# Mamba and expert block on eight cores: bound step, checks, last pair, store, warm matmuls and GpSimd's pause rearranged

### Which function is being tuned?

```python
h = _layernorm(x) * (1 + ca) + sa
x = x + ga * mamba(h)          # conv of 4 taps, silu, softplus delta, scan over 16 states, gate, out_proj
h = _layernorm(x) * (1 + cb) + sb
logits = h @ router_w.T        # 16 experts, 4 groups, 2 groups kept, 4 experts kept
g = einsum('td,edf->etf', h, gate_w); u = einsum('td,edf->etf', h, up_w)
y = einsum('etf,efd->etd', silu(g) * u, down_w)
routed = einsum('etd,te->td', y, combine)
x = x + gb * (routed + silu(h @ sh_gate_w) * (h @ sh_up_w) @ sh_down_w)
```

### Which lines change?

- `bound_u` goes from behind `t_direct` to behind the near half's delta.
- `check_own` goes from behind the sixth `raw` to the end of the scan stage; `check_decays` from behind the seventh `raw` to ahead of it.
- GpSimd waits, ahead of the third of its six pieces, for the norm's low half.
- The last pair's second unit gets bank 0 for its down product, and its first unit has a semaphore of its own.
- The output is multiplied in one operation and stored in one transfer.
- The branch hints of SyncE and GpSimd go.
- `WARM` goes from 6, 2, 2, 2, 8 to 6, 3, 2, 4, 5.

```diff
--- before.py
+++ after.py
@@ -111,7 +111,7 @@
         return [buffer[:, int(end - w):int(end)] for w, end in zip(widths, ends)]
 
     x_all, mask_all = dram("x", [P, PADDED]), dram("mask", [P, PADDED])
-    out = nc.dram_tensor("out", [OWN, DM], F32, kind="ExternalOutput").ap().rearrange("(s p) d -> s p d", p=P)
+    out = nc.dram_tensor("out", [OWN, DM], F32, kind="ExternalOutput").ap().rearrange("(s p) d -> p s d", p=P)
 
     with ctx:
 
@@ -245,7 +245,7 @@
         router = sem("router")
         g_ps, u_ps, sg_ready, raw_ready = sem("g_ps"), sem("u_ps"), sem("sg_ready"), sem("raw_ready")
         down_ps, weighed_ready, routed_ready, acc_ready = sem("down_ps"), sem("weighed_ready"), sem("routed_ready"), sem("acc_ready")
-        unrouted_ready, summed, all_summed = sem("unrouted_ready"), sem("summed"), sem("all_summed")
+        unrouted_ready, summed, all_summed, last_half = sem("unrouted_ready"), sem("summed"), sem("all_summed"), sem("last_half")
         out_ready, out_done = sem("out_ready"), sem("out_done")
 
         ACT_LOADS = [(cvec[:, 0:2], "cvec"), (w_mod01, "w_mod01")]
@@ -262,6 +262,10 @@
         def unit(q):
             return 2 * q
 
+        def down_bank(q, i):
+
+            return bank[0] if q == PAIRS - 1 and i == 1 else ps_down[(q - 1) % DOWN]
+
         def flat(ap):
             return ap.rearrange("p m l -> p (m l)")
 
@@ -275,7 +279,7 @@
         def start_run(engine, r):
 
             if r == 1:
-                engine.wait_ge(out_done, SUB * 16)
+                engine.wait_ge(out_done, 16)
             else:
                 engine.wait_ge(run_done, r - 1)
 
@@ -284,7 +288,9 @@
             name = engine.engine.name
             engine.wait_ge(flag_ready, 1)
             failed = engine.value_load(flag[0:1, 0:1])
-            engine.br_cond(failed == 0, on_true=f"end_{name}", on_false=f"general_{name}").branch_hint(ahead)
+            over = engine.br_cond(failed == 0, on_true=f"end_{name}", on_false=f"general_{name}")
+            if ahead is not None:
+                over.branch_hint(ahead)
             with nc.body(f"general_{name}", valid_engines=[engine.engine]):
                 for r in range(1, CHUNKS + 1):
                     run(r)
@@ -299,9 +305,8 @@
                     sp.dma_start(dst[:], sources[name]).then_inc(done, 16)
 
                 def store(t):
-                    for s in range(SUB):
-                        sp.wait_ge(out_ready, t * SUB + s + 1)
-                        sp.dma_start(out[s], out_sb[:, s]).then_inc(out_done, 16)
+                    sp.wait_ge(out_ready, t + 1)
+                    sp.dma_start(out, out_sb[:]).then_inc(out_done, 16)
 
                 def run(r):
                     start_run(sp, r)
@@ -310,7 +315,7 @@
                     sp.dma_start(mask[:], mask_all[:, at:at + TOK]).then_inc(all_in, 16)
                     if r == CHUNKS:
                         store(1)
-                        sp.wait_ge(out_done, 2 * SUB * 16)
+                        sp.wait_ge(out_done, 32)
 
                 at = (CHUNKS - 1) * VALID
                 sp.dma_start(x[:, COLS[FAR]], x_all[:, at:at + OWN]).then_inc(x_in[FAR], 16)
@@ -323,10 +328,9 @@
                 load(w_gate, "w_gate", w_big[0])
                 load(w_up, "w_up", w_big[1])
                 load(w_down, "w_down", w_big[2])
-                ahead = sp.mark_branch_hint_location()
                 store(0)
-                general_path(sp, run, ahead)
-                sp.wait_ge(out_done, SUB * 16)
+                general_path(sp, run, None)
+                sp.wait_ge(out_done, 16)
 
             @block.tensor
             def _(pe):
@@ -525,7 +529,10 @@
                         pe.wait_ge(summed, t * LAST_STEPS + 2 * SUB * (q - DOWN - WEIGHED))
                     for i in range(2):
                         for s in range(SUB):
-                            last = mm(tokens_of(ps_down[(q - 1) % DOWN], i * SUB + s), tokens_of(act_o[:, q], i * SUB + s), w_down[:, unit(q) + i])
+                            last = mm(tokens_of(down_bank(q, i), i * SUB + s), tokens_of(act_o[:, q], i * SUB + s), w_down[:, unit(q) + i])
+                        if q == PAIRS - 1 and i == 0:
+                            last.then_inc(last_half, 1)
+                            pe.wait_ge(sg_ready, (t + 1) * PAIRS)
                     last.then_inc(down_ps, 1)
 
                 def unrouted_sum(t):
@@ -894,6 +901,8 @@
                 def low_weights():
                     dve_wait("t_one1")
                     for piece in range(PIECES):
+                        if piece == 2:
+                            pool.wait_ge(mid_dve.sem, mid_dve.done("h_lo"))
                         units = slice(piece * LOW_PIECE, (piece + 1) * LOW_PIECE)
                         for k in range(2):
                             pool.wait_ge(hi_ready, 2 * (piece * LOW_PIECE // 9) + k + 1)
@@ -918,9 +927,8 @@
                 gates()
                 products()
                 low_weights()
-                ahead = pool.mark_branch_hint_location()
                 tail(0)
-                general_path(pool, run, ahead)
+                general_path(pool, run, None)
 
             @block.vector
             def _(dve):
@@ -1094,6 +1102,8 @@
                     softplus_lost(NEAR)
                     softplus_base(NEAR)
                     softplus_delta(NEAR)
+                    bound_u(check, 0)
+                    bound_u(check, 1)
                     pe_wait("B_far")
                     V.tensor_mul(uB[:, :, SCANNED[FAR]], u[:, :, SCANNED[FAR]], both(ps_Bfar[:, 0:LENGTH[FAR]], LENGTH[FAR])).then_inc(
                         front_dve.step("uB_far"), 1)
@@ -1103,8 +1113,6 @@
                         V.tensor_mul(d_zero[:, :, at:at + LENGTH[part]], delta[:, :, SCANNED[part]], uB[:, :, SCANNED[part]]).then_inc(
                             front_dve.step(f"d_{PART[part]}"), 1)
                     V.tensor_mul(t_direct[:], delta[:, :, OWN_COLS], uzS[:]).then_inc(front_dve.step("t_direct"), 1)
-                    bound_u(check, 0)
-                    bound_u(check, 1)
                     own_wait("d_near")
                     for m in range(TILES):
                         act_wait(f"a_near{m}")
@@ -1120,6 +1128,7 @@
                     pool_wait("gates")
                     V.reciprocal(inv_gb, gb_bounded).then_inc(front_dve.step("inv_gb"), 1)
                     check_pairs(check)
+                    check_own(check)
 
                 class Router:
 
@@ -1233,10 +1242,13 @@
 
                 def weigh(t, q):
 
-                    dve.wait_ge(down_ps, t * (PAIRS - 1) + q)
                     if q == WEIGHED + 1:
                         dve.wait_ge(unrouted_ready, t + 1)
                     for i in range(2):
+                        if q == PAIRS - 1 and i == 0:
+                            dve.wait_ge(last_half, t + 1)
+                        else:
+                            dve.wait_ge(down_ps, t * (PAIRS - 1) + q)
                         for s in range(SUB):
                             at = (2 * (q - 1 - WEIGHED) + i) * SUB + s
                             if at == 4 * SUB:
@@ -1245,7 +1257,7 @@
                                 dve.wait_ge(summed, t * LAST_STEPS + at - SUB + 1)
                             cols, e = slice((i * SUB + s) * DM, (i * SUB + s + 1) * DM), 2 * (q - 1) + i
                             part = so_far[:, s * DM:(s + 1) * DM]
-                            V.scalar_tensor_tensor(part, ps_down[(q - 1) % DOWN][:, cols], combs[:, s, e:e + 1], part, ALU.mult, ALU.add).then_inc(
+                            V.scalar_tensor_tensor(part, down_bank(q, i)[:, cols], combs[:, s, e:e + 1], part, ALU.mult, ALU.add).then_inc(
                                 summed, 1)
 
                 def add_routed(t):
@@ -1283,10 +1295,8 @@
                     route_weights(t, steps)
                     raw(t, 5)
                     if t == 0:
-                        check_own(check)
+                        check_decays(check)
                     raw(t, 6)
-                    if t == 0:
-                        check_decays(check)
                     raw(t, 7)
                     weigh(t, WEIGHED + 1)
                     raw(t, 8)
@@ -1296,9 +1306,9 @@
                     if t == 0:
                         raise_flag()
                     weigh(t, WEIGHED + 4)
-                    for s in range(SUB):
-                        dve.wait_ge(summed, (t + 1) * LAST_STEPS - SUB + s + 1)
-                        V.tensor_mul(out_sb[:, s], so_far[:, s * DM:(s + 1) * DM], gb_row).then_inc(out_ready, 1)
+                    dve.wait_ge(summed, (t + 1) * LAST_STEPS)
+                    V.tensor_mul(out_sb[:], so_far.rearrange("p (s d) -> p s d", d=DM), gb_row.unsqueeze(1).broadcast_to([P, SUB, DM])).then_inc(
+                        out_ready, 1)
 
                 def run(r):
                     done = all_dve.sem
@@ -1405,7 +1415,7 @@
 
 
 CHECK_STEPS = 24
-WARM = [6, 2, 2, 2, 8]
```

(1 more changed line is left out.)

### What does the profiler show before the change?

One profiled execution on the slowest core, in us unless ns is written; L12 is line 12 of the kernel. 1 busy time (PEld: TensorE's weight loads), 2 busy tenths in 40 slices (PEclk: granted clock), 3 DMA queues, 4 the chain that ended last, 5 costly groups with the idle time before them and its releaser, 6 DMA issues.

```text
span 75.7 us, 1388 instructions; the slowest of 8 cores (74.6 to 75.7 us)
## 1 busy us (share of the span) xinstructions
PE 64.0 (85%) x370; PEld 51.7 (68%) x370; DVE 50.7 (67%) x132; ACT 37.5 (50%) x77; POOL 26.4 (35%) x40
## 2 busy tenths in 40 slices
PE   2999999999999999159998998999999999973000
PEld 1346968885877587057776767999999899862000
DVE  0001298881589989999920289977997799898800
ACT  0612697649977966995002459332223998300000
POOL 4200000000857910830699999700000049820000
PEclk9999999999999999995599999999999999999955
DMA  0798999999200000000000000000000000000011
GB/s 0 202 209 214 261 360 360 351 282 331 87 9 4 0 0 0 0 0 0 0 4 0 0 0 0 9 0 0 0 0 4 0 9 0 0 0 0 4 47 40
DMA packets 1963, 5.28 MB, mean 70 GB/s; under 512 B 352, under 2 KB 1120, under 8 KB 1568
## 3 DMA queue, kind: packets, MB, share of 16 engines
q1 hardware_dynamic: 1520, 4.89, 20.8%
q10 hardware_dynamic: 432, 0.26, 1.9%
HBM read 5.02 MB, written 0.13 MB: 68 GB/s over the span
## 4 chain that ended last, share of the span: by engine, by line
PE 65%; DVE 17%; issue 9%; ACT 2%; DVEq 1%; ACTq 0%
PE bank L334 65%; DVE unrouted L1248 3%; DVE v_base L1033 2%; DVE t_direct L1105 2%; DVE h_hi L1263 1%; DVE h_lo L1265 1%; DVE work L1103 1%; DVE uB L1098 1%; DVE zC L1093 1%; DVE uC L1089 1%; DVE v_base L1040 1%; DVE xs L1261 1%; ACT sq L770 1%; DVE bound L958 1%; DVE unrouted L1254 1%
## 5 line engine op out<-in xcount | busy, mean ns | idle before, releaser
L334 PE MATMUL bank<-warm 128*128 128x512 bf16 x32 | 10.6, 472 | 1.4 <-DVE warm L1051 1.4
L334 PE MATMUL bank<-w_down,work 128*128 128x128 f32 x72 | 9.7, 278 | 0.5 <-DVE work L1232 0.4
L334 PEld LDWEIGHTS bank<-w_down,work 128*128 128x128 f32 x72 | 8.8, 191 | 0.9 <-issue 0.9
L786 ACT ACTIVATE work<-bank 128x512 f32<-128x512 f32 x9 | 5.5, 611 | 7.2 <-PE bank L334 7.2
L908 POOL TENSOR_TENSOR weighed<-weighed 128x512 f32<-128x512 f32 x3 | 3.9, 1301 | 13.2 <-ACT weighed L762 13.0
L900 POOL TENSOR_TENSOR w_gate_lo<-w_gate,w_gate_hi 128x384 fp32r<-128x384 f32 x6 | 6.4, 1059 | 3.8 <-DVE scale L1121 3.8
L334 PEld LDWEIGHTS bank<-warm 128*128 128x128 bf16 x32 | 3.6, 116 | 5.6 <-issue 3.7
L1232 DVE TENSOR_TENSOR work<-work,bank 128x512 f32<-128x512 f32 x9 | 6.1, 683 | 0.6 <-ACT work L786 0.6
L900 POOL TENSOR_TENSOR w_up_lo<-w_up,w_up_hi 128x384 fp32r<-128x384 f32 x6 | 6.2, 1030 | 0.0
L883 POOL TENSOR_SCALAR A_neg<-A_pos 128x32 f32<-128x32 f32 x1 | 0.3, 292 | 16.4 <-ACT A_pos L725 16.4
L762 ACT ACTIVATE weighed<-bank,combs 128x128 f32<-128x128 f32 x16 | 4.6, 426 | 1.1 <-DVE combs L1226 1.1
(11 more groups left out here) (195 smaller groups left out, 153.6 us busy)
## 6 DMA issues: line engine op xcount, KB each, us to landing
w_gate<-w_gate_in SPq DMA_DIRECT2D x1, 1152.0 KB, 7.7
w_up<-w_up_in SPq DMA_DIRECT2D x1, 1152.0 KB, 11.0
w_down<-w_down_in SPq DMA_DIRECT2D x1, 1152.0 KB, 13.4
lates<-lates_in SPq DMA_DIRECT2D x1, 272.0 KB, 5.8
setup<-setup_in SPq DMA_DIRECT2D x1, 263.0 KB, 3.4
w_mod<-w_mod_in SPq DMA_DIRECT2D x1, 256.0 KB, 5.6
projs<-projs_in SPq DMA_DIRECT2D x1, 144.0 KB, 5.5
x_sb<-x ACTq DMA_DIRECT2D x1, 128.0 KB, 3.1
```

Source lines behind the costliest of these rows:

```text
L334: return nc.tensor.matmul(out, lhsT, rhs, start=start, stop=stop)
L786: A(sg[:, q % SG_RING], ps_g[q % 2][:], ACT.Silu).then_inc(sg_ready, 1)
```

### How fast was the old version?

| What | Number |
|---|---|
| median of 3 runs | 77.9 us (77.57 to 78.22) |
| the profiled execution's own time | 77.36 us |
| its span, slowest core (core 5; cores 74.6 to 75.7) | 75.7 us |
| busy: TensorE, VectorE, ScalarE, GpSimd | 64.0, 50.7, 37.5, 26.4 us |
| chain that ended last: TensorE, VectorE, issue, ScalarE | 65, 17, 9, 2% of the span |
| granted TensorE clock, mean of core 5 | 0.953 |
| same, 19th and 20th of 40 slices (34.1 to 37.9 us) | 0.5; 0.9 or more in all but the last two others |
| the norm's products end (`ps_xc2`, L482) | 40.6 us |
| low half of the norm (L1265) | 44.84 us, takes 1.03 us |
| GpSimd's twelve low-half operations (L900) | 36.58 to 48.68 us |
| router step with GpSimd idle (L1222) | 58.00 us, takes 0.17 us |
| VectorE idle between L980 and the next `raw` | 60.00 to 60.57 us |
| two multiplications of the output (L1301) | 71.23 us, take 0.47 us together |
| store of the output, both halves (L304) | 71.57 us, takes 2.39 us |

### Did it help?

New time over old: 0.991, so faster.

The changed kernel takes 77.36 us in the median of 20 runs (76.26 to 81.15), the kernel before 77.89 us (20 runs, 77.31 to 78.90): 0.991 of it, with a 95% interval of 0.988 to 0.994. That is 0.5 us less, where 2.5 us less was forecast, and the time lies outside the range given.

What follows compares the result with a forecast made beforehand. TensorE was taken to bound the middle of the span, VectorE the stretch from the router to the weights and the tail. 0.8 + 0.7 + 0.5 + 0.2 = 2.2 us, raised to 2.5, gave 75.4 us, range 73.6 to 77.0.

Steps and rivals of the forecast that it cites:

- the price of the overlap: At the router: eight low pieces beside it where three were, some 5 us more overlap, leaving 0.8 us of 3.3.
- The give-back: From the router's start to the experts' weights: 2.5 us of the earlier start lost to GpSimd's operations beside VectorE.
- The lead of the router: At the router's start: it begins about 3.3 us earlier, after the norm's matmul chain ends 2.7 us earlier.
- The 0.3 us that the prediction added on top: On the whole sum: less overlap damage than taken could add up to 2 us, so 2.2 was raised to 2.5 us.
- The pause's own gain: At the norm: with GpSimd paused, VectorE's high half, 1.11 us beside it, takes about half; the low half likewise.
- The third part of that step: At the norm's end: five closing warm matmuls instead of eight no longer hold the router's product; no separate size.
- The bound's step: Mid-span: its products fill TensorE's 2.42 us idle, the clock should stay up, the norm's matmul chain ends 2.7 us earlier.
- The stall that the prediction named as the way to no gain: Dense experts' stage: TensorE, now ahead, stalls for VectorE's products and its clock falls; time 78.3 us.
- The tail: Behind the experts' weights, VectorE's: minimum moved, gap closed, one multiplication for two; 0.7 + 0.5 + 0.2 us.
- the 0.68 us minimum: In VectorE's tail: this operation leaves for an idle stretch, counted as 0.7 us.
- a 0.5 us gap: In VectorE's tail, behind the minimum: this gap closes, counted as 0.5 us.
- a multiplication saved: At the output, on VectorE: one wide multiplication replaces two, 0.1 to 0.2 us.

Runs made afterwards that it cites:

- the front half alone: Kernel before with only the bound's step ahead of VectorE's large products, GpSimd's pause and the new warm matmul counts: 79.49 us, 1.019 of the kernel before.
- all but the front half of the change: Kernel before with the checks moved, last pair split, one output multiplication and store, branch hints gone: 75.96 us, 0.977 of the kernel before.

### Why was the prediction right or wrong?

The direction was right, the size was not: a gain of 2.5 us was forecast, to 75.4 us, and 0.5 us came, 77.9 to 77.4 us.

**The main cause: GpSimd's pause.** With the two lines of the pause taken out of the changed kernel, and nothing else, it took 75.65 us, 0.970 of the kernel before (0.964 to 0.976), against 0.991 (0.988 to 0.994) with them: 1.6 us of the missing 2. GpSimd makes the low halves of the weights in twelve operations of about 1 us each. They block VectorE's small router steps (1.03 to 1.05 us for eight columns, 0.16 us with GpSimd still), VectorE's second product stands behind those steps in its queue, and TensorE's second down product waits for it. The pause puts GpSimd's end 1.23 us later in the mean (50.03 against 48.80 us) and on the two cores where the norm is late 2 to 3 us later, the second product 0.90 us later, and TensorE's idle from 0.2 to 2.1 us up to 1.9 to 2.7 us. On cores 0 to 3 alone the second product is 0.52 us and the output 0.88 us later. Behind that idle the granted clock fell, to a mean of 0.72 to 0.77 in the stretch from 51 to 57 us, on seven of eight cores; without the pause on one. And it hits the cores that set the time: with it every core has eight operations behind the router's first step, without it a core whose norm is late has five and takes 6.6 to 6.7 us to the second product in place of 8.0 to 8.8. The Trainium skill, SBUF — State Buffer, "Who interferes with whom", says that a VectorE instruction with two inputs in SBUF contends with a GpSimd instruction that reads SBUF; the trace agrees, as the two-input steps end with GpSimd's operation, while VectorE's large product, with one input in PSUM, keeps its 0.67 us beside it.

**The step that failed first** was the price of the overlap. The prediction moved the router 3.3 us ahead and gave 2.5 us back for eight of GpSimd's operations beside it in place of three, so that 0.8 us should be left at the experts' weights. The router did start 2.86 us earlier, but from its first step to the second product VectorE took 8.57 us in place of 5.51, and the second product came 0.20 us later than before, the weights 0.26 us later. The give-back was 3.06 us at the product and 3.12 us at the weights, all of the lead and more. What it is made of can be counted: VectorE gets about one two-input step done for each of GpSimd's operations. Seven such steps of the router took 5.7 us beside GpSimd and 1.2 us without. By cores and kernels the stretch is 4.5 us with none or two operations beside it, 5.5 us with three, 6.5 to 6.7 us with five, 7.6 to 8.3 us with seven and 8.0 to 8.8 us with eight. With four of the six pairs of operations left out, the kernel took 73.0 us: the operations beside the router, with the idle and the low clock behind them, hold 4.2 us of the changed kernel (0.991 less 0.937 of 77.9).

**The sum, term by term.** In the profiled executions the slowest core's span gained 0.3 us (75.7 to 75.4) where 2.5 us was forecast. The lead of the router fell short by 0.44 us (2.86 for 3.3). The give-back was 0.62 us more (3.12 for 2.5). From the weights to the end 1.26 us came for 1.4. The 0.3 us that the prediction added on top, for less damage by the overlap than it took, did not come; the damage was larger. And the slowest core kept 0.70 us less than the mean core, a term that the prediction put at nothing.

**The pause's own gain was overrated.** The prediction credited it with half of each of the norm's two steps, from the 1.11 us of the high half. In the changed kernel without the pause the high half takes 0.35 us on five of eight cores anyway and 0.55 to 0.56 us on the others, and TensorE does not wait for the low half. The prediction weighed gain and damage of the pause together with those of the earlier norm and never asked what the pause alone does to GpSimd's end. The third part of that step was right: with five warm matmuls in place of eight at the norm's end, the router's product starts 0.14 us behind its operand in place of 0.61 us.

**The bound's step**, put ahead of VectorE's large products, did what was foreseen in the mean: TensorE's idle of 2.42 us ahead of the bound's products is gone, and the norm's products end at 37.6 to 37.8 us on six of eight cores, before at 40.6 on the slowest. That the clock would stay up at the direct products held on those six (1.97 us for eight matmuls); on two it fell (3.25 and 3.45 us), and these are the two slowest cores of the execution. In the three other kernels that were run with this step moved it fell on two, three and four of eight cores. The metric is the slowest core, and a mean does not show that.

**The stall that the prediction named as the way to no gain** (TensorE ahead, waiting for VectorE's product, the clock falling in the experts' stage) is what happened. It was given as a rare case and was the rule; its time of 78.3 us did not come, because what was saved behind the weights paid for it: with the front half alone the kernel took 79.49 us.

**The tail**, from the experts' weights to the end, was forecast at 1.4 us; with all but the front half of the change the kernel took 75.96 us, 0.977 of the kernel before, 1.8 us. Its parts came for other reasons than those given. Of the two checks 1.2 us was forecast, for the 0.68 us minimum that leaves VectorE and a 0.5 us gap that closes behind it, and 1.1 us was measured (12.74 to 11.66 us from the experts' weights to the output's multiplication, with the checks alone moved, on another chip). That the two agree is in part luck: no gap closed, as VectorE now waits 1.44 to 1.77 us for ScalarE, where it waited 0.56 us on most cores; but the second check, moved away from GpSimd's sums, takes 1.6 us in place of 3.8, the same blocking as at the router, which the prediction did not count. The changed kernel shows only half of the 1.1 us: 11.67 us on core 0, where the clock held between 51 and 57 us, and 12.24 to 12.33 us on the seven others. Without the pause it is 11.67 to 11.68 us on the seven cores where the clock held and 12.25 us on the one where it fell. The clock is not the only way to the longer stretch, though: with the front half left out it never fell between 51 and 57 us, and four cores took 12.11 to 12.14 us. The term that was missed is the store: counted as 0.1 to 0.2 us for a multiplication saved, it is worth 0.7 us behind the last multiplication (3.55 to 2.87 us in the mean). The second of two issues took up to 1.95 us, which is a part of it. What the split last pair, the missing hints and the new counts of warm matmuls are worth was not tried by itself; the checks' 1.1 and the store's 0.7 us leave nothing of the 1.8 us for the first two, as an estimate across two chips.

Together: the rest gives 1.8 us and the pause takes 1.6. The front half without the pause gives another 0.5 us by the medians (0.977 to 0.970), but the intervals of these two (0.972 to 0.981 and 0.964 to 0.976) overlap, so that this part is not shown. That the kernel without the pause took 75.65 us, close to the forecast of 75.4, is therefore luck as far as the forecast's terms go.

### What carries over to other kernels?

Before work is moved out of one engine's way, find the last instruction that it delays: here GpSimd's end, not its place beside the norm, set when VectorE's second product and TensorE's down product could come, and a wait on the norm tied that end to the latest core. When one engine blocks another instruction by instruction, count the blocker's operations that will stand beside the small steps, one step for each, and look for such pairs elsewhere: here the same blocking sat in the second check and cost 2.2 us of VectorE. Where several parts of a change can each be taken out, measure each alone: the change less two lines took 75.65 us, where the whole took 77.36.

### What did the hardware show unexpectedly?

- VectorE's two-input steps of eight columns took 0.16 to 0.17 us alone and up to 1.03 to 1.05 us beside GpSimd, each ending with GpSimd's operation (0.43 and 0.86 us where it began in the middle of one); one with an operand in PSUM (128x512) took 0.67 to 0.69 us both ways.
- Two stores of 64 KB, 0.4 us apart: the issue of the second took between 0.38 and 1.95 us, and on core 5 each landed 3.1 to 3.4 us behind its issue; one store of 128 KB was issued in 0.40 us and landed 2.4 us later.
- Behind the same idle of TensorE ahead of its second down product, 2.69 to 2.70 us, the granted clock fell on five cores and held at 1.00 on core 0 in one execution; behind 2.09 to 2.10 us it fell on core 1 and held on cores 3 and 4 in another. Behind the 0.23 to 1.51 us of the five other cores of that second execution it did not fall. The longer idle makes a fall likely and does not decide it.
